# Softmax sums and denominators from one product, shared FFN groups among the last attention turns, and h by two operations of VectorE

**Profiler page.** One profiled execution on the slowest core, in us unless ns is written; L12 is line 12 of the kernel. 1 busy time (PEld: TensorE's weight loads), 2 busy tenths in 40 slices (PEclk: granted clock), 3 DMA queues, 4 the chain that ended last, 5 costly groups with the idle time before them and its releaser, 6 DMA issues.

```text
span 511.7 us, 11243 instructions
## 1 busy us (share of the span) xinstructions
PE 387.8 (76%) x3226; PEld 281.4 (55%) x3227; DVE 285.6 (56%) x895; ACT 204.9 (40%) x535; POOL 257.1 (50%) x447
## 2 busy tenths in 40 slices
PE   2858899959987887686751684999999999998630
PEld 0534565636655555464430563877777777876520
DVE  4444556645985697647416253344444445444797
ACT  1123445525552553233122122565555556652210
POOL 0433233345558765457573652276776777775000
PEclk9878999969998997758565689799999999999985
DMA  8522233200001111112120246354444545420876
GB/s 263 169 92 89 90 94 95 92 9 20 21 21 55 67 65 38 48 54 95 70 86 29 94 166 217 93 158 142 150 127 154 159 127 167 153 64 15 314 248 243
DMA packets 35353, 56.95 MB, mean 111 GB/s; under 512 B 7081, under 2 KB 26352, under 8 KB 35312
## 3 DMA queue, kind: packets, MB, share of 16 engines
q1 hardware_dynamic: 28400, 38.60, 24.8%
q0 software_dynamic: 6912, 17.84, 9.3%
HBM read 32.33 MB, written 24.53 MB: 111 GB/s over the span
## 4 chain that ended last, share of the span: by engine, by line
PE 43%; POOL 17%; DVE 16%; issue 14%; ACT 4%; DMA 4%; SPq 1%; POOLq 0%; DVEq 0%; ACTq 0%
PE bank L1388 14%; POOL tokens_by_expert L555 8%; PE bank L1404 7%; PE bank L1378 4%; DVE rt L818 2%; PE bank L1312 2%; PE bank L1182 2%; PE bank L1202 2%; POOL pw_out L487 2%; DVE mx L671 2%; DMA w_f<-results_by_token 2%; PE bank L1397 2%; DVE w_f L941 2%; PE bank L1138 2%; DMA scratch<-in_wmod 2%
## 5 line engine op out<-in xcount | busy, mean ns | idle before, releaser
L583 POOL DMA_INDIRECT results_by_token<-scratch,isel x80 | 78.2, 977 | 50.2 <-DVE scratch L933 28.3
L1388 PE MATMUL bank<-w_f,qt 128*128 x320 | 85.7, 391 | 1.2 <-ACT qt L1096 0.7
L1096 ACT ACTIVATE qt<-bank,mod_cols 128x128 f32<-128x128 f32 x160 | 64.4, 453 | 52.8 <-PE bank L1378 51.6
L555 POOL DMA_INDIRECT tokens_by_expert<-zrow,idx x64 | 62.9, 983 | 40.5 <-DVE idx L757 24.9
L919 DVE TENSOR_TENSOR qt<-qt,bank 128x128 f32<-128x128 f32 x80 | 23.0, 288 | 79.4 <-ACT qt L1104 79.4
L1388 PEld LDWEIGHTS bank<-w_f,qt 128*128 128x128 f32 x320 | 56.0, 195 | 7.8 <-issue 2.4
L818 DVE RECIPROCAL rt<-bank 128x256 f32<-128x256 f32 x16 | 28.1, 1758 | 41.0 <-PE bank L1202 40.7
L1404 PE MATMUL bank<-w_f,qt 128*128 x160 | 47.9, 382 | 0.0
L1138 PE MATMUL bank<-cb_s 128*128 128x512 bf16 x120 | 41.4, 420 | 3.7 <-DVE mx L671 3.7
L671 DVE TENSOR_REDUCE mx<-bank 128x4 f32<-128x512 f32 x64 | 39.6, 681 | 4.0 <-PE bank L1162 4.0
L1378 PE MATMUL bank<-cf_s,xt 128*128 128x128 f32 x160 | 31.6, 281 | 11.8 <-issue 11.8
(11 more groups left out here) (194 smaller groups left out, 773.4 us busy)
## 6 DMA issues: line engine op xcount, KB each, us to landing
xt<-tokens_by_expert SPq DMA_DIRECT2D x80, 144.0 KB, 2.1
w_f<-results_by_token SPq DMA_DIRECT2D x16, 512.0 KB, 4.8
w_f<-in_wbig SPq DMA_DIRECT2D x16, 432.0 KB, 4.8
tokens_by_expert<-zpad SPq DMA_DIRECT2D x17, 144.0 KB, 2.6
x_all<-in_x SPq DMA_DIRECT2D x16, 128.0 KB, 3.6
out<-x_all SPq DMA_DIRECT2D x16, 128.0 KB, 2.9
vv<-vv SPq DMA_DIRECT2D x31, 48.0 KB, 1.9
results_by_token<-scratch,isel POOLq DMA_INDIRECT x80
```

The source lines that it names most:

```text
L555: g.indirect_dma_start(out=z_dram, out_offset=bass.IndirectOffsetOnAxis(ap=idx[:, n, k:k + 1], axis=0), in_=zrow[:, n, :], in_offset=None) ...
L583: g.indirect_dma_start(out=y_dram, out_offset=bass.IndirectOffsetOnAxis(ap=isel[:, i:i + 1], axis=0), in_=fy[:, i % 4, :], in_offset=None, ...
L1096: a.activation(ht[:, i, k, :], banks[BK_FT + i][:, P * k:P * (k + 1)], ACT.Identity, bias=mod_cols[:, k:k + 1], scale=mod_cols[:, 2 + k:3 ...
L1388: last = mm(banks[BK_FG + i][:, 0:2 * F], ht[:, i, k, :], w_f[:, bass.ds(offs[0][t.d % UN] + (2 * GU + 2 * F * k), 2 * F)], start=(k == 0) ...
```

**Old kernel.**

| what | before |
|---|---|
| time, median of 3 runs | 513.45 us (506.77 to 517.14) |
| the profiled execution | 513.75 us, span 511.7 us |
| busy share PE, PEld, DVE, ACT, POOL | 76%, 55%, 56%, 40%, 50% |
| mean granted TensorE clock | 0.878 of full speed |
| the path that ended last | PE 43%, POOL 17%, DVE 16%, issue 14%, ACT 4%, DMA 4% |
| scatters to the table by expert | 64 of 983 ns on POOL |
| reciprocal of the denominators | 16 of 1758 ns on DVE |
| maxima | 64 of 681 ns on DVE |

**Reference program.**

```python
h = layernorm(x) * (1 + ca) + sa
xn = h * rsqrt(mean(h * h) + 1e-6) * rms_w
q, k, v = rope(xn @ wq), rope(xn @ wk), xn @ wv
scores = where((qi >= ki) & (qi - ki <= 64), q @ k.T * scale, min)
x = x + ga * (softmax(scores) @ v) @ wo
h = layernorm(x) * (1 + cb) + sb
topk_weight, topk_idx = route(h @ gate_weight.T)         # groups, then the top 4
routed = sum over the chosen experts e of weight_e * swiglu_e(h)
shared = (silu(h @ sh_gate.T) * (h @ sh_up.T)) @ sh_down.T
x = x + gb * (routed + shared)
```

**Change tried.** Sums and denominators come from one product: the weights of a value product are 32 wide, 16 values, a column of ones and zeros, so that 8 products of 256 columns stand in place of 32 of 128. ScalarE copies the result out, TensorE transposes it, VectorE takes the reciprocal of 128x16 denominators and multiplies, TensorE transposes back, ScalarE copies. h is made by two operations of VectorE (subtract the mean and scale, a turn ahead; multiply by the inverse root and shift) in place of one of ScalarE and two of GpSimd; the sum of the rope products goes from GpSimd to VectorE. The shared FFN covers three groups of 512 tokens instead of two ahead of the expert tiles, with part of their products inside turns 20 and 21. GpSimd's work on the gated weights and on the low halves of the shared weights stands at the end of turns 7 to 11, and parts of the setup at other turns. `wo` is loaded by one DMA in its own order. Left out of the diff: waits, the removed helpers of ScalarE, the loads, and the order of the last sums.

```diff
-VW = 3 * HD
+VW = 2 * HD
...
-NCA = NC // 2
+NCA = 3
...
+            gated = {7: (0,), 8: (1,), 10: (2,), 11: (3,)}
...
-                        pool.wait_ge(s_z, min(j - 2, NT))
+                        pool.wait_ge(s_h, min(j - 2, NT))
...
                     g.tensor_tensor(pw_out[:, i, :], pw_in[:, 1 - i, :], nhalf, ALU.pow).then_inc(s_pow, 1)
-                    pool.wait_ge(s_pow, j)
-                    if live(n1):
-                        g.tensor_scalar(nm[:, i, 0:1], mv[:, 0, n1 % 2, 0:1], pw_out[:, i, 0:1], -1.0, ALU.mult, ALU.mult).then_inc(s_nm1, 1)
-                    if live(n6):
-                        g.tensor_scalar(nm[:, i, 1:2], mv[:, 1, n6 % 2, 0:1], pw_out[:, i, 2:3], -1.0, ALU.mult, ALU.mult).then_inc(s_nm2, 1)
...
-                if j == 9:
-                    pool.wait_ge(s_whi, 2)
-                    for at, n_, to in ((0, 2 * GU, 0), (DOWN0, 2 * D, 2 * GU)):
-                        g.tensor_tensor(ws_lo[:, to:to + n_], w_f[:, at:at + n_], ws_hi[:, to:to + n_].bitcast(F32),
-                                        ALU.subtract).then_inc(s_wlo, 1)
-                if live(n1):
-                    pool.wait_ge(s_z, n1 + 1)
...
-                    g.tensor_tensor(h, z, mod_rows[:, 1, :], ALU.mult).then_inc(s_hm, 1)
-                    pool.wait_ge(s_hm, n1 + 1)
-                    g.tensor_tensor(h, h, mod_rows[:, 0, :], ALU.add).then_inc(s_h, 1)
-                if live(n2):
-                    pool.wait_ge(s_ra, 2 * n2 + 2)
...
-                    g.tensor_tensor(qk_s[:, :, 0:HD], rope_a.rearrange("p (n d) -> p n d", d=HD),
-                                    rope_b.rearrange("p (n d) -> p n d", d=HD), ALU.add).then_inc(s_ro, 1)
-                if 10 <= j < 14:
-                    if j == 10:
-                        pool.wait_ge(s_su, SETUP_STEPS)
-                    at = DOWN0 + 2 * D + (j - 10) * 4 * D
-                    g.tensor_tensor(w_f[:, at:at + 4 * D].rearrange("p (n d) -> p n d", d=D),
-                                    w_f[:, at:at + 4 * D].rearrange("p (n d) -> p n d", d=D),
-                                    bc(gb_row[:], 1, 4), ALU.mult).then_inc(s_wgb, 1)
...
+                for i in gated.get(j, ()):
...
+                    at = DOWN0 + 2 * D + i * 4 * D
+                    g.tensor_tensor(w_f[:, at:at + 4 * D].rearrange("p (n d) -> p n d", d=D),
+                                    w_f[:, at:at + 4 * D].rearrange("p (n d) -> p n d", d=D),
+                                    bc(gb_row[:], 1, 4), ALU.mult).then_inc(s_wgb, 1)
+                for at, n_, to in {9: ((0, 2 * GU, 0),), 10: ((DOWN0, 2 * D, 2 * GU),)}.get(j, ()):
+                    pool.wait_ge(s_whi, j - 8)
+                    g.tensor_tensor(ws_lo[:, to:to + n_], w_f[:, at:at + n_], ws_hi[:, to:to + n_].bitcast(F32),
+                                    ALU.subtract).then_inc(s_wlo, 1)
...
             def body(j):
                 n1, n2, n3, n5, n6 = j - 1, j - 2, j - 3, j - 5, j - 6
-                if live(n5):
-                    dve.wait_ge(s_od, n5 + 1)
-                    if n5:
-                        dve.wait_ge(s_at, n5)
-                    v.reciprocal(rec, banks[BK_C][:, D:2 * D]).then_inc(s_rc, 1)
-                    dve.wait_ge(s_rc, n5 + 1)
-                    if n5:
-                        dve.wait_ge(s_wo, n5)
-                    v.tensor_tensor(attnt, banks[BK_C][:, 0:D], rec, ALU.mult).then_inc(s_at, 1)
+                i = j % 2
+                if live(n1) or live(n6):
+                    dve.wait_ge(s_pow, j)
+                if live(n1):
+                    dve.wait_ge(s_hm, n1 + 1)
...
+                    v.scalar_tensor_tensor(h, z, pw_out[:, i, 0:1], mod_rows[:, 0, :], ALU.mult, ALU.add).then_inc(s_h, 1)
+                if live(n6):
+                    if n6 >= 2:
+                        dve.wait_ge(s_z2, n6 - 1)
+                    v.scalar_tensor_tensor(nm[:, i, 1:2], mv[:, 1, n6 % 2, 0:1], -1.0, pw_out[:, i, 2:3], ALU.mult, ALU.mult).then_inc(s_nm2, 1)
                 if live(n2):
                     dve.wait_ge(s_proj, n2 + 1)
                     dve.wait_ge(s_pow, j)
-                    if n2:
-                        dve.wait_ge(s_ro, n2)
...
                     v.scalar_tensor_tensor(rope_a.rearrange("p (n d) -> p n d", d=HD), src, rrms, cos, ALU.mult, ALU.mult).then_inc(s_ra, 1)
                     v.scalar_tensor_tensor(rope_b.rearrange("p (n i j) -> p n i j", i=HD // 2, j=2), sw, rrms, sin,
                                            ALU.mult, ALU.mult).then_inc(s_ra, 1)
+                    dve.wait_ge(s_ra, 2 * n2 + 2)
+                    if n2:
+                        dve.wait_ge(s_qtr, n2)
+                        dve.wait_ge(s_ktr, n2)
+                    v.tensor_tensor(qk_s[:, :, 0:HD], rope_a.rearrange("p (n d) -> p n d", d=HD),
+                                    rope_b.rearrange("p (n d) -> p n d", d=HD), ALU.add).then_inc(s_ro, 1)
+                if j == 2:
+                    setup_copies()
+                if j == NT + 4:
+                    route_scores(4)
+                    route_groups(4)
+                if j >= NT + 4:
+                    act_(0 if j == NT + 4 else 2)
                 if live(n3):
-                    maxima(n3)
+                    maxima(n3, (0, 1))
+                if live(n5):
+                    pv = banks[BK_C][:].rearrange("p (h d) -> p h d", h=NH)
+                    dve.wait_ge(s_on, n5 + 1)
+                    v.reciprocal(rden[:], pv[:, :, HD]).then_inc(s_rd, 1)
+                    dve.wait_ge(s_rd, n5 + 1)
+                    if n5:
+                        dve.wait_ge(s_atr, n5)
+                    v.tensor_tensor(attn.rearrange("p (h d) -> p h d", h=NH), pv[:, :, 0:HD], bc(rden[:], 2, HD), ALU.mult).then_inc(s_at, 1)
+                if live(n3):
+                    maxima(n3, (2, 3))
+                if j == NT + 4:
+                    act_(1)
                 if live(n6):
                     dve.wait_ge(s_lg, n6 + 1)
                     v.tensor_scalar(logits[:, n6, :], banks[BK_A][:, D:D + NE], 1.0, None, ALU.mult).then_inc(s_lgr, 1)
+                for b in range(len(BATCHES) - 1):
+                    if j == chosen(b) + 1:
+                        route_places(b, banks[BK_A][:, D + NE:D + NE + HW])
                 if live(n5):
                     dve.wait_ge(s_wo, n5 + 1)
...
+                if j == NT + 4:
+                    low(0)
+                    route_top(4)
+                    route_weights(4)
+                    low(1)
+                if j == NT + 5:
+                    low(2)
+                    act_(3)
+                    low(3)
+                for b in range(len(BATCHES) - 2):
                     if j == routed(b):
                         route_scores(b)
                         route_groups(b)
-                    if j == late:
+                    if j == chosen(b):
                         route_top(b)
                         route_weights(b)
...
+                    if j == 0:
+                        setup_rows()
+                    else:
+                        dve.wait_ge(s_h, j)
+                    v.scalar_tensor_tensor(z, x_all[:, j, :], mv[:, 0, j % 2, 0:1], mod_rows[:, 1, :], ALU.subtract, ALU.mult).then_inc(s_hm, 1)
                 if j == 0:
-                    setup_rows()
-                if j == 1:
-                    setup_copies()
+                    setup_weights()
+                if j == 3:
                     setup_rest()
             turns(dve, body)
             b = len(BATCHES) - 1
             route_scores(b)
+            add_shared(0, 0)
             route_groups(b)
-            act_(0)
+            add_shared(0, 1)
             route_top(b)
-            low(0)
+            act_(4)
+            low(4)
             route_weights(b)
-            act_(1)
-            low(1)
             route_places(b, banks[BK_C][:, 0:HW])
+            add_shared(1, 0)
             tile_table()
...
+            act_(5)
+            low(5)
+            add_shared(1, 1)
+            table_rows()
+            add_shared(2, 0)
+            add_shared(2, 1)
...
+                if j >= NT + 4:
+                    silu(0 if j == NT + 4 else 2)
...
+                if live(n5):
+                    act.wait_ge(s_atr, n5 + 1)
+                    if n5:
+                        act.wait_ge(s_wo, n5)
+                    a.activation(attnt, banks[BK_C][:, 0:D], ACT.Copy).then_inc(s_att, 1)
...
+                for at, n_, to in {8: ((0, 2 * GU, 0),), 9: ((DOWN0, 2 * D, 2 * GU),)}.get(j, ()):
+                    act.wait_ge(s_wl, 16 * NT)
+                    a.activation(ws_hi[:, to:to + n_], w_f[:, at:at + n_], ACT.Copy).then_inc(s_whi, 1)
+                if live(n4):
+                    act.wait_ge(s_pv, n4 + 1)
+                    if n4:
+                        act.wait_ge(s_on, n4)
+                    a.activation(ot[:], banks[BK_C][:], ACT.Copy).then_inc(s_ot, 1)
+                if j == NT + 4:
```

(147 more changed lines are left out.)

179 lines of the change are left out of this document (66 added, 113 removed).

**Forecast.** In attention no engine is full; a loop through three of them sets the pace. 513.45 less 7 (attention), 4 (last logits to first expert tile) and 3 (tail) gave about 499 us, between 484 and 515.

**Outcome.** Run time went up by 3.9%.

| | before | after |
|---|---|---|
| time, median | 513.56 us (506.77 to 519.61, 10 runs) | 530.89 us (527.10 to 534.55, 10 runs) |
| ratio, 95% interval | | 1.0392 [1.0336, 1.0449] |
| the profiled execution, span | 513.75, 511.7 us | 524.13, 522.0 us |
| mean granted TensorE clock | 0.878 | 0.841 |
| PE, DVE, ACT, POOL busy | 76%, 56%, 40%, 50% | 77%, 56%, 41%, 41% |

The changed kernel is slower by 3.9%; 499 us had been forecast. The profiled execution of it is quicker than all ten timed ones, so the two traces show 10.3 us of the 17 us between the medians; where the other 7 us pass is not seen in them.

A forecast was written before the change was run, and what follows sets the result against it.

The forecast's parts named there:

- 1.76 and 1 us off, 0.4, 0.45 and 0.75 on: Attention loop: reciprocal and value products come off; second half of h, rope sum, small reciprocal and multiplication go on DVE.
- 0.5 us less for a plain turn: Attention turns without extra burden: net of work taken off and given back on the loop, 0.5 us less each.
- 7 us less for attention: All attention turns together, plain ones included: about 7 us shorter.
- turns with a burden: Attention turns with four scatters or gated weights lose 1.5 us each; low halves save about 7, eight scatters 2.5 each.
- three turns with eight scatters: Attention turns with eight scatters: POOL sheds about 2.5 us in each of three.
- A turn with four scatters and no routing: Five attention turns with four scatters: POOL's chain hid most of the reciprocal, so each loses about 1.5 us.
- the turns with gated weights: Four attention turns: gated weights now stand behind h_lo on POOL, 1.5 us more.
- The turn of the low halves: Attention: low halves of the shared weights no longer stop one turn for about 7 us.
- From the last logits to the first expert tile: End of routing, 39 us before: ranks come 8 us sooner after the last logits; net 4 us less.
- The last logits: End of routing: last logits come 4 us later, with six shared products instead of four ahead of the first expert tile.
- The tail: Last 46.7 us: one group of shared work less frees DVE of 4.5 us, transfers stay; 3 us less.
- The way to the other side that was named: DVE additions behind inverse roots stretch every turn 1.5 us, shared products delay last routing; about 521 us; slower 0.11.

**Why the prediction was wrong.**

**The main cause.** The new way of making sums and denominators is what turned the change into a loss. With it undone and all the rest of the change kept, the kernel took 514.59 us (ratio to before 1.0026 [0.9965, 1.0087]) in place of 530.89; put alone into the kernel before, it cost 1.7% (1.0166 [1.0082, 1.0250]) of the 3.9% that the whole change cost, so by these ratios the rest of the loss comes only where it meets the other parts. It takes a 1.76 us reciprocal away, but puts a copy and transposes ahead of the division and transposes back and a copy behind it, on the way from the value products to x1 (the sum of residual and attention output), with the output projection behind the score product. In one plain turn value products to x1 took 5.5 us before (53.58 to 59.07) and 8.2 after (57.75 to 65.97). VectorE, which goes in program order, now waits 57.7 us in all ahead of x1 (56.4 with the new way alone, nothing with it undone), and behind x1 stand routing, the statistics and through them GpSimd's inverse roots, which open the next turn. Before, VectorE's wait of 41.0 us in all stood behind those, ahead of the reciprocal: the work behind x1 was hidden in the time until the value products came. Which piece of the new way costs how much (the hand-overs, or the later place of the output projection) was not run apart.

**What failed first: the price of the new way, and the turns with routing.** The prediction balanced the operations on the loop (1.76 and 1 us off, 0.4, 0.45 and 0.75 on), named x1 behind the score product, and came to 0.5 us less for a plain turn and 7 us less for attention. For VectorE's wait ahead of x1 and for what stands behind it the sum had nothing. In the profiled executions turns 6 to 20 took 19.8 us more (213.3 to 233.1). The four turns in which VectorE routes four tiles, for whose routing nothing was counted, went from 50.5 to 69.4 us, 18.9 of the 19.8. With routing put behind the statistics the two of them in which it had stood ahead of the inverse roots got 3.0 and 1.8 us shorter, and the turns after them 2.3 and 1.1 us longer: routing is on the loop there. (The sum had a slip too. Its terms for turns with a burden, 7.5 and 6 us more, 7 and 7.5 less, leave 1 us less. Of 22 turns those terms take 13, so plain turns add at most 4.5: 5.5 us, not 7.)

**What failed second: the clock of TensorE was not thought of.** The granted clock in the attention turns (60 to 275 us) fell from 0.84 to 0.75 of full speed; in one routing turn it fell from 1.00 to 0.70. It goes with the new way of sums and denominators: 0.76 with that part alone, 0.82 with it undone. With 24 unused products a turn the changed kernel took 520.85 us, 10.0 us less, the clock in the attention turns was 0.83, and that routing turn ran at 1.00 and took 14.7 us instead of 16.9. By the profiled executions the attention turns gained 5.8 us, though the execution as a whole did not get shorter. So a part of the loss comes through the clock, by these two measures 6 and 10 of the 17 us. The longer path costs without it: at a whole clock that turn still took 14.7 us, before 11.9.

**What failed third: relief of GpSimd turned into a wait.** 2.5 us were expected back in each of three turns with eight scatters. They took 50.4 us, before 48.2. GpSimd had less to do, but then waited longer for ScalarE's high halves of h2: 6.17 and 4.28 us in the first two of these turns, before 2.97 and 1.72. Why those came late was not tried by itself. In the same way GpSimd's idle time ahead of the inverse roots rose from 24.8 to 58.0 us without being the loss: with the new sums and denominators undone it was 57.7 us, and the kernel as a whole lost nothing.

**The parts together.** Call the new sums and denominators the first part. The other parts cost nothing alone as a whole (0.3%, and the interval holds 0), the first part 1.7%, all of them 3.9%. In the profiled executions turns 6 to 20 take 213.3 us before, 220.0 with the first part alone, 221.2 with the other parts alone and 233.1 with all. So the other parts lengthen the attention turns too, by 7.9 us, and gain 5.7 us behind them; together the two cost 19.8 us there, more than the 15 of both alone (the execution with the other parts alone was 2.5 us above its median). The four routing turns do not show this: 50.5 us before, 62.0 with the first part alone, 61.9 with the other parts alone, 69.4 with all. That fits a loop on which the inverse roots stand, with h, the rope sum (0.48 and 0.49 us on VectorE) and GpSimd's late work (gated weights and low halves, now at the end of its turns) beside them; which of these adds what was not run apart. Putting that late work ahead of its scatters helped nothing (533.82 us), because it then slows VectorE's h (2.57 us in place of 0.48). Nor is the cure to put the new path early: with that the kernel took 544.91 us, and in a plain turn of it the maxima waited 2.54 us for the transposes.

**What was right.** A plain turn does get shorter: the one plain turn of the changed kernel took 11.1 us where plain turns took 11.7, as forecast. A turn with four scatters and no routing took 13.4 us; forecast were 1.5 us more than the 11.9 of such a turn before. Of the turns with gated weights, 1.5 us more by the forecast, the first went from 11.7 to 13.6 us and the second from 11.7 to 14.9, with the granted clock at 0.77. The turn of the low halves went from 19.1 to 14.5, a gain of 4.6 where 7 had been put down: the low halves, moved to two turns, now slow VectorE beside them (2.03 us for an operation of 0.48). From the last logits to the first expert tile the changed kernel takes 1.3 us less (39.2 to 37.9), where 8 were forecast. The last logits came 15.9 us later, where 4 were forecast for the shared products; 14.2 of these came from the turns ahead of them. The tail gained 2.7 us, 3 forecast. The way to the other side that was named (h and the rope sum stretch every turn by 1.5 us, 521 us) was not what decided: with both kept and only the values undone, turns 6 to 20 took 7.9 us more, half a us a turn, and the kernel as a whole lost nothing.

**What stays open.** The traces of the two profiled executions show 10.3 of the 17 us; where the rest passes they don't tell. How much of the loss comes through the clock is known only roughly: 5.8 us by the profiled executions, 10.0 by the medians, and the unused products did not bring the clock back in every turn. Whether the output projection, moved alone ahead of the score product, would hide x1 was not run. A schedule that keeps the short reciprocal and hides x1 was not found.

**What to carry to other kernels.**

A cheap operation that needs more hand-overs can cost more than a dear one, as the reciprocal of 0.24 us in place of 1.76 did here: before trading, look at where each in-order engine's wait stands, and at what stands behind it. Work that is free because it runs inside a wait (here routing, 3.5 us) becomes part of the loop as soon as the wait moves ahead of it, so the turns that carry such work must be summed on their own and not by the plain turn. Here the new wait was paid twice, the second time through TensorE's clock. And an engine's idle time is no measure of a loss: GpSimd waited as long ahead of the inverse roots in the kernel that lost nothing.

**What the runs showed of the hardware.**

An operation of GpSimd can hold up one of VectorE that needs nothing from it. With GpSimd's late work put early, VectorE's `scalar_tensor_tensor` with two inputs in SBUF took 2.57 us beside GpSimd's gated weights, and 0.48 us without. The routing's `tensor_tensor` took 2.27 us beside them, 0.21 elsewhere. Timeline of the changed kernel, turns 9 and 10:

```profile
109.05 2.37 POOL L509 TENSOR_TENSOR ws_lo<-w_f,ws_hi 128x1024 fp32r<-128x1024 f32 x1
...
109.67 2.03 DVE L898 SCALAR_TENSOR_TENSOR rt<-x_all,mv,mod_rows 128x256 f32<-128x256 f32 x1
...
122.71 2.36 POOL L504 TENSOR_TENSOR w_f<-w_f,gb_row 128x1024 f32<-128x1024 f32 x1
122.87 2.27 DVE L670 TENSOR_TENSOR gtmp<-r_bufs 128x48 f32<-128x48 f32 x1
```

In each pair VectorE's operation starts later and ends just after GpSimd's, 0.28 and 0.07 us behind it; GpSimd's own takes about as long as in the kernel before (2.36 us). The Trainium skill, page "SBUF — State Buffer", section "Who interferes with whom", says that a VectorE instruction with two SBUF inputs contends with a GpSimd instruction that reads SBUF, and that whoever issues first holds the shared ports for the whole instruction. The trace agrees, with 2.27 us in place of 0.21.

TensorE's clock came down in turn 8 of the changed kernel behind short waits: the granted clock was 1.00 from 82 to 84 us, 0.73 from 84 to 88.8 and 0.50 during the score product from 88.86 us. Timeline of it:

```profile
84.08 0.44 PE L1306 MATMUL bank<-cf_s,zrow 128*128 128x128 f32 x2 [1.55 <-ACT zrow L1013]
...
85.50 0.39 PE L1162 MATMUL bank<-cb_s 128*128 128x512 bf16 x1 [0.98 <-DVE mx L647]
...
88.86 2.09 PE L1206 MATMUL bank<-qt,kt 17*128 17x256 f32 x16
```

The score product took 2.09 us there, and 1.15 us in turn 6, which ran at the full clock (2.4 GHz): it ran at the half level, 1.2 GHz. The Trainium skill, page "TensorE: Matmul & The Clock Gate", section "Terms", describes a monitor of TensorE's activity that gates its clock to half rate; the trace agrees, with the granted clock of 0.50 and the two lengths. In this kernel with 24 unused products a turn the clock from 60 to 275 us rose from 0.75 to 0.83.
